# Destination rows of a graph kernel: turned once and read back broadcast, or transposed in each group

## The diff under test

The destination indices of all forty tiles, which lie as a 125 x 40 tile, are transposed once in the first group, copied by ScalarE, and stored as 40 rows of 125 to DRAM. For each group but the last, SyncE reads the four rows of the group back, broadcast to 125 partitions, into one buffer (`dst_row`), and VectorE compares with that. The last group keeps its own four transposes. In the first two iterations of the table loop nothing changes; ahead of the third stand the wait for the copy, the store, the wait for the store and the read for group 0.

```diff
@@ -144,9 +145,13 @@
     at_ea_all = at[0]
     ea_all = place("ea_all", [P, ET, D], F32)
     n_across = place("n_across", [P, GT], F32)
+    at_same_last = at[0]
     same_last = [place(f"same_last{j}", [P, (j + 1) * LE], F32R) for j in range(GT - 1)]
     same_last.append(place("same_last3", [P, GT * LE], F32R, at_ea_all + RING * H * 4))
+    dst_row = place("dst_row", [P, GT * LE], F32, at_same_last)
+    dst_turned = place("dst_turned", [P, LE], F32, at_same_last + 2016)
     at_end = at[0]
+    assert at_same_last + 2016 + LE * 4 <= at_end
 
 
     w1_in = place("w1_in", [P, XC, H], F32, at_h)
...
@@ -372,7 +380,18 @@
             sp.dma_start(w3b_in, W3[H:2 * H, :].rearrange("(c p) n -> p c n", p=P)).then_inc(loaded_w3b, 16)
             sp.dma_start(b3_row, row(b3)).then_inc(loaded_b3, 16)
             sp.wait_ge(loaded_b3, 16)
+            def load_dst(g):
+                if g > 0:
+                    sp.wait_ge(same_ready, g)
+                lanes = dst_rows[g * GT:(g + 1) * GT, :].rearrange("(a j) p -> a (j p)", a=1)
+                sp.dma_start(dst_row[0:LE, :], lanes.to_broadcast([LE, GT * LE])).then_inc(dst_row_in, 16)
+
             for i in range(PIECES):
+                if i == 2:
+                    sp.wait_ge(dst_copied, 1)
+                    sp.dma_start(dst_rows, dst_turned[0:ET, :]).then_inc(dst_stored, 16)
+                    sp.wait_ge(dst_stored, 16)
+                    load_dst(0)
                 t, n = i * PIECE, min(PIECE, PT - i * PIECE)
                 if i >= 2:
                     sp.wait_ge(table_set[i % 2], 16 * (i // 2))
...
@@ -383,6 +402,8 @@
                 sp.dma_start(tile_, row(v)).then_inc(loaded_rows, 16)
 
 
+            for g in range(1, NG - 1):
+                load_dst(g)
             sp.wait_ge(turned_x, XC * NG)
             sp.dma_start(w34_in[:, 0:KC, :], W3[0:H, :].rearrange("(c p) n -> p c n", p=P)).then_inc(loaded_w3a, 16)
             sp.dma_start(w34_in[:, KC:2 * KC, :], W4.rearrange("(c p) n -> p c n", p=P)).then_inc(loaded_w4, 16)
...
@@ -728,8 +749,6 @@
                 if c == 0:
                     pe.wait_ge(eat_ready, g if past(g) else 1)
                 elif c == 1:
-                    if past(g - 1):
-                        pe.wait_ge(same_ready, g - 1)
                     if past(XC * g):
                         pe.wait_ge(ft_split, XC * g)
                 else:
...
@@ -751,14 +770,10 @@
                                      ident[0:LE, 0:LE])
                 t.then_inc(turned_ea, 1)
 
-            def turn_dst(g):
-
-                pe.wait_ge(dst_sum_ready, g + 1)
-                pe.wait_ge(ft_split, XC * (g + 2))
-                for j in range(GT):
-                    t = pe.transpose(ps[0:LE, TURN + 1, j * LE:(j + 1) * LE],
-                                     dst_sum[0:LE, j:j + 1].to_broadcast([LE, LE]), ident[0:LE, 0:LE])
-                t.then_inc(turned_dst, 1)
+            def turn_dst():
+
+                pe.wait_ge(dst_float, 2)
+                pe.transpose(ps[0:ET, ROWS + 1, 0:LE], dst_f[0:LE, :], ident[0:LE, 0:LE]).then_inc(turned_dst, 1)
 
             def turn_last():
 
...
@@ -809,6 +824,8 @@
             def z_tile(g, j):
                 if isinstance(g, int) and g == 0 and j == 0:
                     pe.wait_ge(w_split, XC + 1 + 2 * KC)
+                if isinstance(g, int) and g == 0 and j == 1:
+                    pe.wait_ge(dst_copied, 1)
                 pe.wait_ge(mish_split, NB * (g + 1))
                 if past(GT * g + j - 1):
                     pe.wait_ge(agg_ready, GT * g + j - 1)
...
@@ -854,6 +871,7 @@
                     mm.then_inc(block_done, 1)
                 turn_chunk(1, 0)
                 turn_chunk(1, 1)
+                turn_dst()
                 keep_warm(ROWS, WARM)
                 for mb in range(KC):
                     if mb < KC - 1:
...
@@ -865,7 +883,6 @@
 
             def group(g):
 
-                turn_dst(g - 1)
                 w1_product(g)
                 z_tile(g - 1, 0)
                 turn_chunk(g + 1, 0)
...
@@ -957,8 +973,6 @@
                     pe.wait_ge(xt_split, a + k - 1)
                 if isinstance(a, int) and a + k == 0:
                     pe.wait_ge(same_last_ready, GT)
-                if isinstance(a, int) and a + k == 1:
-                    pe.wait_ge(same_ready, NG - 1)
                 for c in range(KC):
                     t = pe.transpose(ps[:, TURN + k % 2, c * P:(c + 1) * P],
                                      x_row[:, k % RING, c * P:(c + 1) * P], ident)
...
@@ -1156,6 +1170,8 @@
                 mish_blocks(0, 0, before_last=lambda: ft_hi(1, 0))
                 for c in range(1, 4):
                     ft_hi(1, c)
+                act.wait_ge(turned_dst, 1)
+                act.activation(dst_turned[0:ET, :], ps[0:ET, ROWS + 1, 0:LE], ACT.Copy).then_inc(dst_copied, 1)
                 act.wait_ge(loaded_w3b, 16)
                 for c in range(KC):
                     weight_hi(w3b[0][:, c, :], w3b_in[:, c, :])
...
@@ -1475,11 +1491,12 @@
 
             def same_dst(g):
 
-                dve.wait_ge(turned_dst, g + 1)
+                dve.wait_ge(dst_row_in, 16 * (g + 1))
+                dve.wait_ge(dst_sum_ready, g + 1)
                 if past(GT * g):
                     dve.wait_ge(sum_done, GT * g)
                 for j in range(GT):
-                    dve.tensor_scalar(same[0:LE, j, 0:LE], ps[0:LE, TURN + 1, j * LE:(j + 1) * LE],
+                    dve.tensor_scalar(same[0:LE, j, 0:LE], dst_row[0:LE, j * LE:(j + 1) * LE],
                                       dst_sum[0:LE, j:j + 1], None, ALU.is_equal).then_inc(same_part_ready, 1)
                 dve.wait_ge(same_part_ready, GT * (g + 1))
                 dve.tensor_tensor(same_below[0:LE], same[0:LE, :, 0:LE].bitcast(F32),
```

More of the change, by code:

```diff
@@ L61, in gnn_kernel @@
     pre = nc.dram_tensor("pre_table", (PT * P, H), F32).ap()
+    dst_rows = nc.dram_tensor("dst_rows", (ET, LE), F32).ap()
     start = -(-nc.sbuf_base // 64) * 64
@@ L237, in gnn_kernel @@
     turned_dst = nc.alloc_semaphore("turned_dst")
+    dst_copied = nc.alloc_semaphore("dst_copied")
+    dst_stored = nc.alloc_semaphore("dst_stored")
+    dst_row_in = nc.alloc_semaphore("dst_row_in")
     same_part_ready = nc.alloc_semaphore("same_part_ready")
```

## The computation

```python
edge_feat = concatenate([x[src], x[dst], edge_attr], -1)   # 512 + 512 + 64
h = mish(edge_feat @ W1 + b1)
messages = mish(h @ W2 + b2)
agg = segment_sum(messages, dst, num_segments=10000)
u = mish(concatenate([x, agg], -1) @ W3 + b3)
y = x + u @ W4 + b4
out = layernorm(x + layernorm(y) * gamma + beta)
```

## The kernel as it stood

| what | value |
| --- | --- |
| median of 3 runs | 1063.81 us (1062.18 to 1067.29) |
| profiled execution | 1062.88 us, span 1061.1 us, granted clock 0.995 |
| TensorE matmul busy | 1040.3 us (98%), 5104 instructions |
| VectorE busy | 819.7 us (77%) |
| ScalarE busy | 703.4 us (66%) |
| GpSimd busy | 548.2 us (52%) |
| DMA | 144.59 MB, mean 136 GB/s |

### One profiled run, no edit

The page is one execution under the profiler, slowest core; times in us unless marked ns, Lnnn a source line. Parts: engine busy times, 40 slices in busy tenths (PEclk is TensorE's granted clock), DMA queues, the critical chain, the costliest instruction groups (busy, mean ns, idle before and its releaser), DMA issues. The chain is left out here.

```text
span 1061.1 us, 17150 instructions
## 1 busy us (share of the span) xinstructions
PE 1040.3 (98%) x5104; PEld 866.1 (82%) x5104; DVE 819.7 (77%) x1474; ACT 703.4 (66%) x1229; POOL 548.2 (52%) x722
## 2 busy tenths in 40 slices
PE   7999999999999999999999999999999999999996
PEld 6788888888888888888787888888888888888885
DVE  4786767676758585858765988898888888888887
ACT  3655455555555555554656878787878787888876
POOL 5321243232323232310143878786968787877787
PEclk9999999999999999999999999999999999999999
DMA  7799733232323222333356455554655555545322
GB/s 221 201 369 371 254 71 71 51 68 54 65 59 60 59 59 59 59 63 96 99 88 195 165 158 163 156 180 149 185 153 164 159 177 165 172 161 174 126 72 81
DMA packets 75361, 144.59 MB, mean 136 GB/s; under 512 B 8960, under 2 KB 11133, under 8 KB 75197
## 3 DMA queue, kind: packets, MB, share of 16 engines
q1 hardware_dynamic: 63162, 112.65, 33.0%
q0 software_dynamic: 12160, 31.46, 14.4%
HBM read 91.36 MB, written 52.72 MB: 136 GB/s over the span
## 5 line engine op out<-in xcount | busy, mean ns | idle before, releaser
L508 POOL DMA_INDIRECT pre_table<-agg,add_now x36 | 61.5, 1708 | 225.1 <-PE ps L741 110.7
L298 PE MATMUL ps<-w_hi,ut_hi 128*128 128x512 f32 x316 | 130.0, 411 | 0.1
L298 PE MATMUL ps<-ft_hi,w_hi 128*128 128x500 f32 x320 | 126.3, 395 | 1.1 <-DVE ft_lo L1455 1.1
L298 PE MATMUL ps<-xt_hi,w3a_hi 128*128 128x512 f32 (+1 forms) x320 | 124.4, 389 | 1.0 <-DVE xt_lo L1643 0.9
L299 PE MATMUL ps<-ft_lo,w_hi 128*128 128x500 f32 x320 | 125.0, 391 | 0.0
L300 PE MATMUL ps<-ft_hi,w_lo 128*128 128x500 f32 x320 | 124.8, 390 | 0.0
L300 PE MATMUL ps<-xt_hi,w3a_lo 128*128 128x512 f32 (+1 forms) x320 | 123.7, 386 | 0.0
L299 PE MATMUL ps<-w_lo,ut_hi 128*128 128x512 f32 x316 | 123.2, 390 | 0.0
L300 PE MATMUL ps<-w_hi,ut_lo 128*128 128x512 f32 x316 | 123.1, 390 | 0.0
L299 PE MATMUL ps<-xt_lo,w3a_hi 128*128 128x512 f32 (+1 forms) x320 | 123.1, 385 | 0.0
L578 POOL TENSOR_TENSOR x_again<-x_again,beta_row 128x512 f32<-128x512 f32 (+1 forms) x79 | 119.6, 1521 | 0.2
(11 more groups left out here) (149 smaller groups left out, 2801.4 us busy)
## 6 DMA issues: line engine op xcount, KB each, us to landing
pre_table<-b_row SPq DMA_DIRECT2D x20, 1024.0 KB, 5.7
x_row<-in_x SPq DMA_DIRECT2D x78, 256.0 KB, 3.9
x_again<-in_x SPq DMA_DIRECT2D x78, 256.0 KB, 2.8
pre_row<-pre_table SPq DMA_DIRECT2D x78, 256.0 KB, 4.0
out_rows<-o_row SPq DMA_DIRECT2D x78, 256.0 KB, 2.9
w_in<-in_L_gnn_W SPq DMA_DIRECT2D x5, 1024.0 KB, 7.1
ea_all<-in_edge_attr SPq DMA_DIRECT2D x1, 1125.0 KB
w3b_in<-in_L_gnn_W SPq DMA_DIRECT2D x1, 1024.0 KB, 26.6
```

The lines of the kernel that those rows point to most:

```text
L298: pe.matmul(out_, lhs[0], rhs[0], start=first, stop=False)
L508: pool.indirect_dma_start(out=pre, out_offset=bass.IndirectOffsetOnAxis(ap=add_now[:, j:j + 1], axis=0), in_=agg[:, j, :], in_offset=None, ...
```

## Expected

The prediction took TensorE to bound the stretch where the change acts: 4.0 us for the removed transposes less 0.5 us at the start, 3.5 us off 1063.8, gave 1060.3 us, with a range of 1057.5 to 1063.5.

## Measured

The edit hardly moved the run time (-0.24%).

The changed kernel took 1061.12 us (median of 20 runs, 1058.88 to 1064.09) against 1063.82 us before (20 runs): a ratio of 0.9976 with a 95% interval of 0.9966 to 0.9985, so 1.6 to 3.6 us less, 2.7 us by the medians.

A forecast was written before the change was run, and what follows sets the result against it.

The forecast's parts named there:

- TensorE bounds the edge groups: Edge groups, 66 to 540 us: TensorE waits only 0.7 us, in the node stage, so whatever leaves its stream leaves the end time.
- The price was read from the starts around the transposes: Start of nine groups: four transposes cost 0.45 of 0.89 us between matmul starts, so 4.0 us in all.
- VectorE's and ScalarE's times count only if they make TensorE wait: Edge groups: what VectorE, ScalarE and the queues gain or lose counts only through waits of TensorE; no size given.
- About 0.5 us would come back at the start: First group: an added transpose and ScalarE copy (0.3 to 0.4 us) ahead of splitting W3's lower half return about 0.5 us.
- The reads of later groups: SyncE's queue: nine reads for later groups are issued a whole group ahead; no cost was put in the sum.
- The strongest way to a slower kernel: Group 0: store and read queue behind table pieces, land some 8 us late and stall TensorE: 1069 us; slower had chance 0.07.
- The sum: Whole kernel: 4.0 us for removed transposes less 0.5 us at the start, 3.5 us off 1063.8, so 1060.3 us.

## Review

### Why the prediction was right, and where it was not

The main cause of the 2.7 us is TensorE's time for the transposes that went. With four idle transposes put back into each of nine groups, and everything else of the change kept, the kernel took 1064.46 us, 1.0007 of the kernel before (0.9998 to 1.0016). With the transposes alone taken out of the kernel before, and VectorE comparing a constant tile instead, it took 0.9965 of it (0.9955 to 0.9976).

- **TensorE bounds the edge groups, so what leaves its stream leaves the end: right.** Both before and after, TensorE waited 0.7 us in all between 66 and 540 us, and each of the nine groups begins 0.44 us sooner where the transposes stood.
- **The price was read from the starts around the transposes, 0.45 us for four, 4.0 us in all: right.** Taking them out alone brought 3.7 us by the ratio (2.6 to 4.8). Eight more in each group cost 7.3 us, 0.10 us each, against a duration of 0.27 us in the trace; by durations the 36 would have promised 9.8 us. The Trainium skill states in "Perfetto Trace Analysis", Identifying the Most-Contended Engine, that the busy share of matmuls is not a good measure of how close a kernel is to the roofline, because pipelined TensorE instructions look smaller in the trace. This case agrees that busy time is no price, but here the records are larger than the price: 0.27 us of busy time, 0.10 to 0.11 us of price.
- **VectorE's and ScalarE's times count only if they make TensorE wait: right, and it cut both ways.** Comparisons of 282 instead of 340 ns were kept when the transposes were put back, and gained nothing. VectorE's wait for a DMA counted as soon as it was long enough.
- **About 0.5 us would come back at the start, through the added transpose and copy: not found.** The copy took 0.26 us where 0.3 to 0.4 had been estimated. With both, the store and all reads kept and one read moved, the ratio was 0.9965, the same as with nothing added at all; these intervals are 2 to 3 us wide, so a price of 0.5 us is not excluded either. The stretch from group 0 to group 1 ran from 76.5 to 79.5 us over eight profiles, the longest in a kernel whose start had not been touched.
- **The reads of later groups (eight; the prediction counted nine) would be issued a whole group ahead: this step failed, for one of them.** The read for group 1 stood in program order behind 19 table pieces and three rows, and was issued at 119.2 to 122.0 us in four profiles. VectorE wanted it 3.6 to 6.3 us after that. It landed after 7.6 to 9.2 us, where the reads of groups 3 to 8, with nothing ahead of them, landed within 3.4 to 3.7 us. So VectorE waited 2.4 to 4.6 us. TensorE has slack for about 3 us of it: where VectorE waited 4.6 and 7.1 us, TensorE's first wait was 1.3 and 4.0 us. At 4.6 us it waited 1.0 us in one execution, which had the transposes put back, and 1.8 us in another, where its granted clock then fell to half (0.86 on average in a window of 10 us) and the group took about 4 us longer. With the read issued between the pieces the wait was gone and the time was 1059.92 us against 1064.49 before; with one more megabyte ahead of it the wait was 7.1 us, TensorE lost about 6 us in that group, and the kernel was no faster than before (0.9999). These two are 5.0 us apart in the same comparison, which shows that lateness of this read costs time; that it cost the changed kernel 1.2 to 1.7 us is an estimate from the ratios, whose intervals overlap.
- **The strongest way to a slower kernel, a row read that lands behind table pieces and stalls TensorE: the mechanism is there, at another read.** It was told of group 0. There the store took 4.0 us from its issue to the issue of the read, and VectorE came to the rows at 73.8 us without a wait. It was group 1 that ran into it. The Trainium skill's page "DMA: Bandwidth & Descriptors", Queues, rings and completion order, states that on each DMA engine descriptors are consumed in ring order. The runs agree: what moved the landing was what stood ahead of the read, not its own 244 KB. With nothing ahead it took at most 3.7 us, behind the last pieces and rows 7.6 to 9.2 us, and with one more megabyte 10.6 us.
- **The sum, 3.5 us off: inside the measured 1.6 to 3.6 us, near its edge, and partly by luck.** Three terms were not as told. The 0.5 us at the start was not found. The late read, put at nothing, cost an estimated 1.2 to 1.7 us. And the edge groups gained more than the distance at the transposes: from group 1 to group 9 the changed kernel's first profile is 4.4 us shorter, where eight times 0.44 is 3.5 us. The other 0.9 us lies in the products with W1, whose matmuls follow each other a little faster in every second group when the transposes are gone. The sum had no such term.

What stays open: the size of the late read's cost is known only to the microsecond or so, since it is nothing in some executions and 4 us in others. The node stage took 472.1 us in the one profile of the kernel before and 472.9 to 474.8 in seven others. Ten of its tiles took mostly 63.5 us before and with the read issued earlier, and 63.7 or more in the other six, among them the one with the transposes put back; so the change does not bring the longer stage by itself, and what does was not tried.

### What to carry to other kernels

Price an instruction on a full TensorE by the distance between the starts around it, not by its duration. When work moves from an engine to a DMA, check each transfer's place in its queue, the first ones after a bulk load above all: a small read that was free in eight groups cost an estimated 1.2 to 1.7 us in the one where it stood, in program order, behind 20 MB of table pieces. And a wait that outlasts the slack of the full engine can cost more than its length, if the engine's clock falls after it: 1.8 us of waiting came to 3.6 to 4.1 us in one execution.

### What the runs showed of the hardware

- A wait of TensorE of 1.3 us, with one of 0.5 us close behind it, and a wait of 4.0 us in another kernel were each followed by a stretch at half clock, 1.2 GHz instead of 2.4: granted clocks of 0.86 and 0.83 in the window of 10 us behind, and matmuls of 512 columns 0.43 us apart instead of 0.23. In a third execution two waits of about 0.5 us were not.
- TensorE's rhythm changed with the transposes. Before, and with them put back, W1 matmuls of 500 columns followed each other at 226.7 ns on average in each of groups 2 to 8. With the transposes gone every second of these groups ran at 223.3 ns instead (averages over the last 17.5 us of each group's W1 product), and groups took 51.4 and 51.9 us in turn where they had taken 52.2 and 52.3. So a pair of groups gained 1.25 us, of which 0.9 us are the transposes themselves. What sets the rhythm was not tried.
- A comparison of 125 x 125 took 278 ns from SBUF and 340 ns from PSUM.
- A broadcast read of 244 KB landed 3.4 to 3.7 us after its issue with nothing ahead of it in its queue, 7.6 to 9.2 us behind table pieces and rows, and 10.6 us with one more megabyte ahead.
